# Fewer early weight casts, half of the first Q moved into slots 0 to 3, and two step 0 weights loaded in column halves

### What does this kernel compute?

```python
x = x + layernorm(attention(layernorm(x)))     # Wq Wk Wv Wo, 16 heads, softmax
x = x + layernorm(scan_block(layernorm(x)))

def scan_block(x):                             # 8 sequences are the 8 steps of the scan for a core
    def step(c, xt):
        ft = sigmoid(xt @ wf.T + c @ uf.T + bf)
        it = sigmoid(xt @ wi.T + c @ ui.T + bi)
        gt = tanh(xt @ wc.T + c @ uc.T + bc)
        return ft * c + it * gt
    c = scan(step, c0, x)
    return tanh(x @ wo.T + c @ uo.T + bo)      # wo and uo here are wo2 and uo2 in the kernel
```

### What does the change do?

The second half of the first Q (4 groups) leaves the head and becomes the first group of slots 0 to 3. Only six weights are cast into the scratch, in 24 quarters: 16 in the odd slots below 32, then one every eighth slot. The other two, wo2 and uo2, are cast by GpSimd's DMA straight from their float32 input into SBUF, when their buffers are free. The weights wi and wc of step 0 are loaded in two column halves each; the first half of wc goes ahead of the second half of wi. SyncE no longer waits for the last group before its next loads.

```diff
@@ head_groups
-            + [("Q", 0, i // 2, i % 2) for i in range(8)])
+            + [("Q", 0, i, 0) for i in range(4)])
@@ fills
-    out = []
+    out = [("Q", 0, zh, 1)] if n == 0 and q == 0 else []
@@ build
-    fw_scr = dscr("fw_scr", [8, 128, 8192], BF16)
+    fw_scr = dscr("fw_scr", [6, 128, 8192], BF16)
...
+    d_fa = {i: sem(f"d_fa{i}") for i in (2, 4)}
@@ group, kind F
                 if i == 0:
+                    t.wait_ge(p_t2e, 4)
+                    t.wait_ge(d_fw[0] if half == 0 else d_fa[2 * half], 16)
+                elif i == 4 and half > 0:
                     t.wait_ge(d_fw[2 * half], 16)
-                    t.wait_ge(p_t2e, 4)
@@ gpsimd
-            if G < 96 and G % 3 == 1:
-                precast(G // 3)
+            if G < 32 and G % 2 == 1:
+                precast(G // 2)
+            elif 32 <= G < 96 and G % 8 == 1:
+                precast(12 + G // 8)
+        g.wait_ge(s_big, len(BIG))
+        g.dma_start(out=fwt[6][:].rearrange("p (f m) -> p f m", f=8),
+                    in_=fw_d[6].rearrange("(f p) m -> p f m", p=128)).then_inc(d_fw[6], 16)
         for u in range(8, 32):
             post_r1(u)
             post_r2(u)
+        g.dma_start(out=uo2[0][:].rearrange("p (f m) -> p f m", f=4),
+                    in_=fw_d[7].rearrange("(f p) m -> p f m", p=128)[:, 0:4, :]).then_inc(d_fw[7], 16)
+        g.wait_ge(d_x1[0], 16 * 12)
+        g.wait_ge(d_x1[1], 16 * 12)
+        g.wait_ge(p_ap, 32)
+        g.dma_start(out=uo2[1][:].rearrange("p (f m) -> p f m", f=4),
+                    in_=fw_d[7].rearrange("(f p) m -> p f m", p=128)[:, 4:8, :]).then_inc(d_fw[7], 16)
@@ sync
+        def fload_half(w, h):
+            s.wait_ge(d_pre[w], 64)
+            s.dma_start(out=fwt[w][:].rearrange("p (f m) -> p f m", f=8)[:, :, h * 512:h * 512 + 512],
+                        in_=fw_scr[w].rearrange("p (f m) -> p f m", f=8)[:, :, h * 512:h * 512 + 512]
+                        ).then_inc(d_fw[w] if h else d_fa[w], 16)
...
                 elif sl == 13:
                     s.wait_ge(s_big, BN[("M", 0, 2, 0)] + 1)
-                    fload(2)
+                    fload_half(2, 0)
                 elif sl == 15:
                     s.wait_ge(s_big, BN[("Q", 7, 3, 1)] + 1)
-                    fload(4)
+                    fload_half(4, 0)
+                    fload_half(2, 1)
+                    fload_half(4, 1)
...
-        s.wait_ge(s_big, len(BIG))
-        fload(6)
...
-        s.wait_ge(d_pre[7], 64)
-        s.dma_start(out=uo2[0][:], in_=fw_scr[7][:, 0:4096]).then_inc(d_fw[7], 16)
-        s.wait_ge(d_x1[0], 16 * 12)
-        s.wait_ge(d_x1[1], 16 * 12)
-        s.wait_ge(p_ap, 32)
-        s.dma_start(out=uo2[1][:], in_=fw_scr[7][:, 4096:8192]).then_inc(d_fw[7], 16)
```

More of the change, by code:

```diff
@@ L263, in build @@
     d_us = [sem(f"d_us{i}") for i in range(3)]
-    d_pre = [sem(f"d_pre{i}") for i in range(8)]
+    d_pre = [sem(f"d_pre{i}") for i in range(6)]
     d_fw = [sem(f"d_fw{i}") for i in range(8)]
+    d_fa = {i: sem(f"d_fa{i}") for i in (2, 4)}
     d_lz = [sem(f"d_lz{i}") for i in range(2)]
```

### What did one profiled run look like?

How to read it: one execution, slowest core, us unless ns; L and a number is a source line. 1 busy time by engine, 2 the same in 40 slices (tenths; PEclk the granted TensorE clock), 3 DMA queues, 4 the chain that set the end, 5 groups by cost and what they waited for, 6 DMA issues and landing times.

```text
span 1356.2 us, 25959 instructions; the slowest of 8 cores (1338.8 to 1356.2 us)
## 1 busy us (share of the span) xinstructions
PE 1298.9 (96%) x8256; PEld 735.2 (54%) x8256; DVE 828.7 (61%) x1460; ACT 571.2 (42%) x1572; POOL 401.4 (30%) x879
## 2 busy tenths in 40 slices
PE   4989999999999999899999999999999999999995
PEld 2577777676776767454444444444444444444442
DVE  6357778787888866574544544545455453226887
ACT  1246666665666655563222222222222222212665
POOL 3014444555555643231110101101010010001776
PEclk9999999999999999999999999999999999999998
DMA  9986878898989967728331222312222112009778
GB/s 198 197 142 110 159 137 151 181 191 188 200 185 196 215 188 259 263 71 289 115 125 47 94 88 84 124 48 94 91 81 94 48 63 78 0 18 354 264 249 247
DMA packets 126085, 200.96 MB, mean 148 GB/s; under 512 B 72672, under 2 KB 78816, under 8 KB 122848
## 3 DMA queue, kind: packets, MB, share of 16 engines
q1 hardware_dynamic: 109536, 172.56, 41.3%
q0 software_dynamic: 16416, 26.74, 15.9%
HBM read 157.34 MB, written 83.89 MB: 178 GB/s over the span
## 4 chain that ended last, share of the span: by engine, by line
PE 78%; DMA 8%; DVE 5%; SPq 3%; POOL 2%; issue 2%; ACT 0%; DVEq 0%; POOLq 0%; ACTq 0%
PE ps_s L434 11%; PE ps_s L446 11%; PE ps_big L446 11%; PE ps_big L434 11%; PE ps_big L321 10%; PE ps_big L309 6%; PE ps_big L347 5%; DMA exr<-xr 3%; PE ps_big L330 3%; PE ps_s L505 3%; PE ps_big L505 2%; PE ps_o L505 2%; SPq L1146 1%; DMA ez<-z_scr 1%; PE ps_o L383 1%
## 5 line engine op out<-in xcount | busy, mean ns | idle before, releaser
L992 POOL TENSOR_SCALAR pn<-p,rl 128x128 bf16<-128x128 f32 x512 | 180.5, 368 | 296.7 <-DVE rl L602 295.7
L877 ACT ACTIVATE p<-ps_s,nm 128x128 f32<-128x128 f32 x512 | 181.8, 368 | 130.1 <-DVE nm L606 126.8
L692 DVE SCALAR_TENSOR_TENSOR ti<-ti,tg 128x512 f32<-128x512 f32 x64 | 44.2, 691 | 141.3 <-ACT tg L928 141.3
L347 PE MATMUL ps_big<-wo,zT 128*128 128x512 bf16 x512 | 123.0, 384 | 3.5 <-DVE kst L596 2.5
L309 PE MATMUL ps_big<-wv,xT 128*128 128x512 bf16 x512 | 124.1, 390 | 1.2 <-DVE zb L588 1.0
L321 PE MATMUL ps_big<-xT,wq 128*128 128x256 bf16 x1024 | 123.5, 276 | 0.2 <-ACT qst L866 0.2
L321 PE MATMUL ps_big<-xT,wk 128*128 128x256 bf16 x1024 | 121.1, 273 | 0.0
L606 DVE TENSOR_REDUCE nm<-ps_s 128x4 f32<-128x512 f32 x128 | 88.3, 690 | 32.7 <-PE ps_s L366 30.0
L321 PEld LDWEIGHTS ps_big<-xT,wq 128*128 128x128 bf16 x1024 | 99.1, 99 | 11.9 <-issue 0.3
L877 ACT ACTIVATION_READ_ACCUMULATOR p<-ps_s,nm 128x1 f32 x512 | 105.1, 205 | 0.0
L321 PEld LDWEIGHTS ps_big<-xT,wk 128*128 128x128 bf16 x1024 | 97.8, 98 | 10.7
(11 more groups left out here) (162 smaller groups left out, 2474.9 us busy)
## 6 DMA issues: line engine op xcount, KB each, us to landing
z_scr<-zb SPq DMA_DIRECT2D x32, 512.0 KB, 8.1
h<-x_scr SPq DMA_DIRECT2D x29, 512.0 KB, 6.1
out<-h SPq DMA_DIRECT2D x28, 512.0 KB, 4.2
xin<-x SPq DMA_DIRECT2D x26, 512.0 KB, 7.1
zb<-z_scr SPq DMA_DIRECT2D x24, 512.0 KB, 4.1
xrb<-xr SPq DMA_DIRECT2D x24, 512.0 KB, 3.5
x_scr<-xrb SPq DMA_DIRECT2D x24, 512.0 KB, 2.9
vst<-v_scr SPq DMA_DIRECT2D x64, 128.0 KB, 7.3
```

What stands on the lines that cost most here:

```text
L347: mm = t.matmul(bank[:], zT[u % 2][:, ft * 128:(ft + 1) * 128], wo[:, ft * D + half * 512:ft * D + half * 512 + 512], start=ft == 0, stop= ...
L877: ex = a.activation(p32[G % 2][:, c], psS[G % 2][:, c], AF.Exp, bias=nm[G % 2][:, pk:pk + 1], accum_out=ls[G % 2][:, pk:pk + 1])
L992: op = g.tensor_scalar(pn[G % 2][:, c], p32[G % 2][:, c], rl[G % 2][:, pk:pk + 1], 1.0, AL.mult, AL.mult)
```

### How long did it take before?

| | |
|---|---|
| median of 3 runs | 1359.08 us |
| profiled execution, its own time | 1357.97 us |
| its span, slowest core (core 7) | 1356.2 us |
| spans of the 8 cores | 1338.8 to 1356.2 us |
| PE busy | 1298.9 us (96%) |
| DVE busy | 828.7 us (61%) |
| ACT busy | 571.2 us (42%) |
| POOL busy | 401.4 us (30%) |
| software DMA queue (the casts, and 3 output adds) | 26.74 MB, 15.9% of 16 engines |
| hardware DMA queue | 172.56 MB, 41.3% |
| HBM read, written | 157.34 MB, 83.89 MB |

### What was expected?

The prediction took TensorE, busy in 96% of the span, to bound the kernel. It summed 1359 - 4 (start of attention) - 5 (step 0) = 1350 us, counting the casts as zero, with a range of 1343 to 1358 us.

### Did it help?

New time over old: 0.9904, so faster.

The kernel after takes 1345.51 us (median of 4 runs, 1345.07 to 1347.67), the kernel before 1360.4 us on the same chip (1356.33 to 1362.25). The ratio is 0.9904, with a 95% interval from 0.9886 to 0.9921. That is 13 to 15 us less, against the 9 us of the forecast; it lies inside the forecast range. In some executions the cores of one die are granted a lower clock and the kernel takes longer; the times in this document leave these out (one of ten with the old casts back, five of nine with 24 casts at the old pace).

A forecast was written before the change was run, and what follows sets the result against it.

The forecast's parts named there:

- The first slots: Start of attention: four Q groups become filler in slots; 3 us of gaps and 1 us of slow work go: -4 us.
- Step 0: Step 0 of the scan: half of wi lands before it is wanted, half of wc perhaps just late: -5 us.
- The casts: From slot 32 on, fewer casts: perhaps 1 us of 3.2 us without TensorE work goes; denser early casts meet no gap.
- The direct casts: Two casts land long before the output stage; larger reads meet step 1 loads near 630 us, may cost 1 us.

### Why the direction was right and the gain larger than forecast

**Main cause.** TensorE does the same work; its gaps became fewer, in three places, of like size: 4.4 us at the first slots, 3.8 us in slots 32 to 95, and 4.3 us in step 0 (means over the eight cores). The direct cast of wo2 gave 3.9 us back at step 1. Undone one at a time, each of the three costs a similar amount: 1351.2 us with the whole Q in the head, 1350.5 us with the old casts, 1351.2 us with the weights loaded whole, against 1345.5 us. With the direct cast of wo2 issued 100 us later the kernel took 1341.0 us.

**The first slots: right in cause and size.** The forecast was 4 us, because the four Q groups fill gaps that the start of the softmax chain leaves. (It took a slot with such a group to last 4.1 us; it lasts 3.7 us, and the gaps closed even so.) The stretch to slot 4 got 4.4 us shorter, the gaps of 0.74, 2.07 and 1.18 us vanished, and with the groups put back into the head all three came back, 4.7 us. A part that the forecast did not see limits it: with the head shorter, TensorE now waits for wq itself, which no core did before: 0.99 us on the slowest core, and up to 8.3 us on a core of the run with 24 casts at the old pace.

**Step 0: right in cause, slightly less in size.** The forecast was 5 us, from a half of wi that lands before it is wanted and a half of wc that is just late. It gave 4.3 us, and whole loads took them away again (135.3 us from slot 96 to step 1, against 130.9). Over the eight cores the wait for wi fell from 2.6 to 0.4 us and that for wc from 2.1 to 1.3. On the slowest core the wait for wc did not shrink (2.05 us, then 2.19 us): its half of 1 MB took 11.9 us to land where the whole took 16.7.

**The casts: right place, size wrong by a factor of four.** The forecast read 3.2 us of gaps on one core and counted 1 us of gain. This is the term that was mis-sized. The other cores of the same trace had the answer: slots 32 to 95 took from 258.5 to 270.4 us, 262.4 in the mean, and after the change 258.5 to 258.8 us. So nearly all gaps of that stretch went: 3.8 us in the mean, 7.3 between the slowest core before and the slowest after. What costs is a cast in every third slot beside the traffic of the early output norm. Its load of xr comes late (7.0 us from issue to landing in median before the change, 4.8 us after, 7.6 us with the old casts back). On the slowest core before, GpSimd waits 5.60 us for it in order and holds back the softmax, VectorE waits 4.91 us behind it, and TensorE stops 2.53 us and then runs one group in 3.35 instead of 1.89 us. Two runs tie this to the casts. With the 32 old casts back, one in every third slot up to slot 94, the stretch took up to 268.7 us again. With 24 casts at the old pace of one in three slots, up to slot 70, slots 32 to 71 took up to 170.0 us instead of 161.4, and slots 72 to 95 97 us on every core. The 16 casts put at every second slot below 32 cost nothing: slots 4 to 31 take 110.0 us in the mean before and after. The 8 casts left above it, one in eight slots, cost next to nothing.

**The direct casts: the danger was named and priced too low.** The forecast said that the larger reads near 630 us might cost 1 us, set that against the 1 us gained from fewer casts, and called the two zero. The cast of wo2 cost 1.2 to 5.7 us by core, 3.9 in the mean; that of uo2 cost nothing that is seen. VectorE waited 17 us for the loads of tile 8 and TensorE 4.12 us for the tile; with the cast issued at 710.9 us instead of 611.7, the seven steps took 595.9 us on every core, as before. The forecast's reason for so little was that wo2 lands long before it is needed. That is true and beside the point: what matters is which loads are under way with it. Before, wo2 was issued behind the loads of tile 8 in SyncE's own queue. The cast is issued ahead of them, from GpSimd's queue, and is under way beside them. The Trainium skill states in DMA: Bandwidth & Descriptors, section Queues, rings and completion order, that each DMA engine takes turns between the queues that have work for it, a packet at a time. The traces agree so far as they can: the slowest load of xr from 605 to 650 us landed after 20.0 us beside the cast, and after 8.5 us when the cast stood later (each on its kernel's slowest core). Whether the other queue, the earlier issue or the float32 source did it was not taken apart; no run sent wo2 as bf16 from GpSimd's queue.

**Why the two errors did not cancel.** In the mean over the cores they do, by luck: the forecast had 1 us gained from the casts against 1 us lost to the direct ones, and these were 3.8 and 3.9 us, so that the mean core gained 9.0 us, the sum of the forecast. But the metric is the slowest core. Gaps that hit some cores by chance make the slowest one worse than the mean: the spans went from 1338.8 to 1356.2 us before and from 1332.8 to 1344.0 us after. The slowest core of the traced executions gained 12.2 us, and the medians 13 to 15. The forecast took every term from one core, and had no term for a narrower spread.

**The clock.** A gap can cost more than its length. Behind the wait of 2.19 us for wc, TensorE was granted half of its clock (0.50, so 1.2 instead of 2.4 GHz), and the group of 8 matmuls took 3.36 us; one of the same shape takes 1.89 us at full clock. A stretch of the slowest core after, then one before (length, busy time of each engine, granted clock, DMA share, GB/s):

```profile
543.40:546.70 3.30, 3.30 (x12) 1.38 (x11) 0.18 (x1) 0.00 (x1) 1.42 (x4) 0.50 0.97 296
```

```profile
562.68:564.40 1.72, 1.72 (x8) 0.78 (x9) 0.18 (x1) 0.40 (x3) 0.81 (x3) 1.00 1.04 400
```

The Trainium skill states in TensorE: Matmul & The Clock Gate, section What's actually happening, that the clock is set by how busy the array has been recently. The traces show such falls behind gaps, but not behind every one: the second line is the group behind a gap of 2.05 us, at full clock and 1.89 us long. So the length of a gap alone does not tell what it costs.

**What stays open.** Each term was undone from the kernel after, and none was added alone to the kernel before. The costs of undoing (5.7, 5.0 and 5.7 us) are of medians of the slowest core, whose intervals overlap; that they add up was not tried. SyncE's dropped wait for the last group of attention was not put back by itself; with it dropped and only the cast of wo2 moved, steps 1 to 7 took 595.9 us as before the change, so no effect of it is seen. Nor was it seen why single cores still had a gap of some 5 us in slots 32 to 71 with the new casts, in the runs with the whole Q in the head and with the whole loads.

### What carries over to other kernels?

On many cores, cut the span at landmarks and compare the stretch on every core before pricing a term: a stretch that takes 258.5 us on one core and 270.4 on another holds a chance wait, and removing it moves the slowest core by more than the mean. Place background transfers where no transfer in flight has an in-order engine waiting for it, or space them out: casts of a quarter weight in every second slot cost nothing below slot 32. In every third slot beside the output norm's loads they cost up to 10 us on a core (268.7 against 258.5 us for slots 32 to 95), and in every eighth slot there next to nothing. The cast of a whole weight cost 3.9 us at the start of step 1 and nothing 100 us later. A transfer that moves from the queue of its neighbours to another engine's queue is no longer held behind them by their order; hold it back by hand.

### What did the runs show of the hardware that was not expected?

A load of half the bytes took 71% of the time (11.9 us against 16.7 us for wc, on the slowest cores). Other loads were under way and its pieces were 1 KB; whether either is the reason was not taken apart. The same cast of 4 MB of float32 into 2 MB of bf16 took 27.9 us beside SyncE's loads (27.4 to 30.6 us by core) and 17.6 us at a calmer place (15.5 to 19.3 us).
